# Score tiles of the second attention layer issued in pairs, with the 99-row products between them

## The chip, the cores and the metric

One core of one Trainium2 chip runs the whole program. The metric is device microseconds of one execution; the median of several is compared. Five engines work side by side, each in the order of its own queue, and wait for each other by semaphores: TensorE (PE; its weight loads are shown apart, as PEld), VectorE (DVE), ScalarE (ACT), GpSimd (POOL) and SyncE (SP), which issues the transfers.

## The reference

Two transformer layers on x of 2 x 1024 tokens by 128. The first has attention with 16 heads of 8, in which only the 16 largest scores of a row are kept and all others count as 0, beside a layer of 8 experts. The second, which the change concerns, has plain attention beside a linear layer on activations and weights rounded to four bits:

```
q, k, v = split into heads of (x @ W.T + b)          # 16 heads of 8 dimensions
energy = einsum('nhqd,nhkd->nhqk', q, k)
attn = softmax(energy / sqrt(8), axis=3)
out = einsum('nhql,nhld->nhqd', attn, v) @ Wo.T + bo
x = x + out + ffn(xn)
```

## The kernel before, in words

Attention goes by units: one head, one batch element and one half (512) of the queries. Each layer has 64 units and steps through slots; a slot works on three units at once, at different stages. `heads` calls the slots of layer 0, lets three of them overlap with the first of layer 1, and then the rest. The order of each engine's queue is written out by hand in that engine's `slot`; nothing reorders it later.

In a slot i of layer 1 (second layer) TensorE does this:

- `phase1(t)`, t = 0 to 3 (S0 to S3 below): the score tiles of unit i, 128 queries by 1024 keys each, from which VectorE takes the largest of each row (L1165). A tile lies in one of two buffers of PSUM, used in turn; `free_tenant` (L1434) lets a tile start when the row maximum of the tile two before it is done. From unit 8 on a tile is two products of 64 rows, one on partitions 0 to 63 of the array's rows, one on 64 to 127, for the two halves of the keys (L1424, L1426). For units 2 to 7 it is two products of 72 rows, one after the other (L1430, L1431).
- `rows` (L1508): GpSimd has turned the four row maxima of unit i - 1 into three bf16 parts (`subtrahends`, `split`); four small products turn them into three rows of PSUM, and ScalarE copies these under the queries (L868).
- `shift` (s0 to s7, L1522): the scores once more, transposed, 128 keys by 512 queries, with the row maximum taken off by three more rows: 99 rows in all. There are three buffers, the `ring`; product kc may start when ScalarE has taken the exponential (L862) of product kc - 3. In a slot, s3 to s7 are of unit i - 2, s0 to s2 of unit i - 1.
- `values` (L1561): exponentials by values, four products at a time, each on 32 columns of the array, all into one buffer `pv`. The first half needs the exponentials 0 to 3, the last half 4 to 7.
- `gather_pair` (L1571), in odd slots: ScalarE has copied `pv` of a pair of units to `ot` (L889), and four products with `fold` gather the 32-column strips. ScalarE copies the result (L884).
- `extra(i)` in 11 of the slots (4, 6, 10, 11, 13, 15, 23, 34, 36, 38, 48): other work of the layer, such as a transposition or a projection, which takes one of the two score buffers in turn as a tenant between the tiles 1 and 2. VectorE copies it out.

ScalarE's queue in a slot: exponentials 1 to 7 of unit i - 2 (after the second, in even slots, the copy of the gathered result), the copy of the rows, in odd slots the copy of `pv`, exponential 0 of unit i - 1.

Of the kernel before, what the change touches and what calls it, by code (L numbers as in the profile page):

```python
# [71 lines left out]
def build(nc, a, out):  # L72
    with ExitStack() as ctx:
# [216 lines left out]
        FIRST_KC, LAST_KC = range(KC // 2), range(KC // 2, KC)  # L290
# [33 lines left out]
        def place(s, lag, l=0):  # L324

            j = (s - lag) % TURN
            if l == 1:
                return j % 2, j // SLOTS, j % SLOTS // 2
            return j // SLOTS, j % SLOTS // 2, j % 2
# [19 lines left out]
        def running(i):  # L349
            return 0 <= i < UNITS  # L350
# [972 lines left out]
        def _(pe):  # L1323
# [80 lines left out]
            def attention(l, next_scores=None):  # L1404
                def scores(i, t):

                    k, x, half = place(i % TURN, 0, l)
                    g = i // TURN
                    if t == 0 and half == 0:
                        pe.wait_ge(s_ld[k][x][l], 64 * g + 64)  # L1410
                    cols = slice(half * CH + t * P, half * CH + (t + 1) * P)
                    if l == 0:
                        n = QT * i + t
                        if n >= 2:
                            pe.wait_ge(s_mr[0], n - 1)
                        to = S[t % 2]
                    else:
                        n = tenant(i, t)
                        free_tenant(n)
                        to = S[n % 2]  # L1420
                    if l == 1 and g > 0:
                        if t == 0 and half == 0:
                            pe.wait_ge(s_up[k][x], 32 * g)
                        pe.matmul(to[:, 0:CH], Qop[k][x][0:64, cols], Kop[k][x][0:64, 0:CH],  # L1424
                                  start=True, stop=True)
                        pe.matmul(to[:, CH:SEQ], Qup[k][x][64:128, cols], Kup[k][x][64:128, :],  # L1426
                                  start=True, stop=True).then_inc(s_S[1], 1)
                        return
                    q = Qop[k][x][0:QROWS, cols]
                    pe.matmul(to[:, 0:CH], q, Kop[k][x][0:QROWS, 0:CH], start=True, stop=True)  # L1430
                    pe.matmul(to[:, CH:SEQ], q, Kop[k][x][0:QROWS, CH:SEQ], start=True, stop=True) \  # L1431
                        .then_inc(s_S[l], 1)
# [61 lines left out]
                def rows(i):  # L1494

                    pe.wait_ge(s_sub[l], i + 1)
                    if l == 0 and i == 0:
                        pe.wait_ge(s_gTc, NCH)
                    if l == 1 and i == 0:
                        pe.wait_ge(s_moc, MOE_STEPS * EXPERTS)  # L1500
                        pe.wait_ge(s_E[0], KC * UNITS - 2)
                    if i >= 1:

                        pe.wait_ge(s_E[l], KC * i - 2)
                    for t in range(QT):
                        p = sub_p[:, t, :, :].rearrange("p a i -> p (a i)") if l == 0 else sub_p[:, t, 0, :]
                        n = XROWS if l == 0 else KROWS
                        m = pe.matmul(ring[2][XROW:n, t * P:(t + 1) * P], p, identb[:, :], start=True, stop=True)  # L1508
                    m.then_inc(s_thr[l], 1)
# [134 lines left out]
                def slot(i):  # L1644
                    s = i % TURN

                    def phase1(t):
                        if l == 0 and i in (UNITS, UNITS + 1):
                            next_scores(i - UNITS, t)
                        elif running(i) and not (l == 1 and i < 2):  # L1650
                            scores(i, t)

                    def lagged(lag, step, *what):

                        if running(i - lag):
                            step(i - lag, lag, *what)

                    def to_rows(j, lag):
                        rows(j)

                    def shift(j, lag, kc):
                        shifted(j, kc, *place(s, lag, l))

                    def mask(j, lag, kc):
                        masked(j, j % 2, kc, *place(s, lag, l))

                    def values(j, lag, kcs):
                        k, x, half = place(s, lag, l)
                        if l == 1:
                            weigh_pair(j, j % 2, k, x, kcs)  # L1670
                            return
                        weigh(j, j % 2, x, j // 2, kcs)

                    def ones(j, lag):
                        unchosen(j, j % 2)

                    def sums(j, lag):
                        gather(j)

                    if l == 0:  # L1680
                        e, m = (i - MOE_SHIFT) // TURN, (i - MOE_SHIFT) % TURN
                        now = 0 <= e < EXPERTS and m in MOE_SLOT
                        phase1(0)
                        lagged(2, mask, 2)
                        lagged(2, shift, 4)
                        lagged(3, sums)
                        lagged(2, mask, 3)
                        lagged(2, shift, 5)
                        lagged(3, ones)
                        phase1(1)  # L1690
                        if i == 1:
                            gathered()
                        lagged(2, mask, 4)
                        lagged(2, shift, 6)
                        lagged(2, mask, 5)
                        lagged(2, shift, 7)
                        if i in MID:
                            between(MID_AT[MID[i]], *MID[i], i)
                        else:
                            lagged(2, values, FIRST_KC)  # L1700
                        phase1(2)
                        lagged(2, mask, 6)
                        if i in MID:
                            pe.wait_ge(s_taken, MID_AT[MID[i]] + 1)
                            lagged(2, values, FIRST_KC)
                        lagged(1, to_rows)
                        lagged(2, mask, 7)
                        lagged(1, shift, 0)
                        lagged(1, shift, 1)
                        if now:  # L1710
                            expert(e, MOE_SLOT[m], i)
                        phase1(3)
                        lagged(1, mask, 0)
                        lagged(2, values, LAST_KC)
                        if now:

                            wait(pe, s_moc, e * MOE_STEPS + MOE_SLOT[m] + 1)
                        lagged(1, shift, 2)
                        lagged(1, mask, 1)
                        lagged(1, shift, 3)  # L1720
                    else:
                        lagged(2, shift, 3)
                        lagged(2, shift, 4)
                        phase1(0)
                        lagged(2, shift, 5)
                        phase1(1)
                        lagged(2, shift, 6)
                        lagged(2, shift, 7)
                        if i in EXTRA:
                            extra(i)  # L1730
                        lagged(2, values, FIRST_KC)
                        lagged(1, to_rows)
                        phase1(2)
                        lagged(2, values, LAST_KC)
                        lagged(1, shift, 0)
                        phase1(3)
                        lagged(1, shift, 1)
                        if s % 2 == 1 and running(i - 2):
                            gather_pair(i - 2)
                        lagged(1, shift, 2)  # L1740
                        if i == UNITS:
                            pe.wait_ge(s_m2[1], TENANTS)
                            pe.wait_ge(s_biased, 4)
                            for c in range(2):
                                values_out(bank[1 + 2 * c], 1, SECOND, range(QT * c, QT * c + QT), None, True, True)
                        if i == UNITS + 1:
                            tail_transposes(0)
                        if i == UNITS + 2:
                            tail_out(0)

                return slot, scores

            def tail_transposes(c):
# [48 lines left out]
```

## Time and profile before

| what | value |
|---|---|
| median of 3 runs | 1465.11 us (1461.48 to 1465.13) |
| the profiled execution | 1464.29 us, its span 1462.5 us |
| PE busy, share of the span | 1299.9 us, 89% |
| DVE busy | 1283.1 us, 88% |
| ACT busy | 1084.8 us, 74% |
| POOL busy | 759.0 us, 52% |

The busy shares are means over the whole program. The second attention layer alone takes about the last 450 us. The engines' busy time counts instructions from start to end, and products of TensorE overlap at their ends, so a PE that is shown as busy can still wait. How far the starts of two instructions lie apart says more than how long one takes.

### The profile page before, as it was taken

To read this page: it belongs to the slowest core of one execution; us is meant where nothing else is said; L and a number is where in the kernel's file an instruction comes from. 1 tells how busy PE (TensorE), PEld (TensorE's weight loads), DVE (VectorE), ACT (ScalarE), POOL (GpSimd) and SP (SyncE) were. 2 spreads that over 40 slices of the span, in tenths; PEclk is the share of its full clock that TensorE was granted. 3 is DMA by queue.
4 is the path that set the end of the run, shared out by engine and by line. 5 is a ranking of instruction groups with operands and counts; after the bars stand their busy time and mean duration, and the time that the engine had idled before them with its cause. 6 is when DMAs were issued, how large, how long until landed. Compare 5 with 4: busy or idle time off the path is not lost.

```text
span 1462.5 us, 26924 instructions
## 1 busy us (share of the span) xinstructions
PE 1299.9 (89%) x8959; PEld 547.6 (37%) x9064; DVE 1283.1 (88%) x1568; ACT 1084.8 (74%) x2166; POOL 759.0 (52%) x2111
## 2 busy tenths in 40 slices
PE   5398988898898989988889889888999999999998
PEld 3133433443333434434344334343433333433333
DVE  7799999999999999899999999993788888788773
ACT  3387778778777778778877877876666777677776
POOL 4657567567667567556768756754132223122121
PEclk9599999999999999999999999999999999999999
DMA  4300000000000000000001000000011121111100
GB/s 107 119 9 17 9 23 18 9 16 25 9 17 11 23 16 9 16 24 11 17 9 60 24 9 16 12 15 9 28 29 35 47 74 49 31 45 47 33 28 15
DMA packets 31314, 41.00 MB, mean 28 GB/s; under 512 B 5156, under 2 KB 15303, under 8 KB 31176
## 3 DMA queue, kind: packets, MB, share of 16 engines
q1 hardware_dynamic: 30664, 38.16, 8.5%
q0 software_dynamic: 512, 1.12, 0.3%
q8 instruction: 73, 1.20, 0.3%
q14 instruction: 65, 0.53, 0.1%
HBM read 25.89 MB, written 7.90 MB: 23 GB/s over the span
## 4 chain that ended last, share of the span: by engine, by line
PE 56%; ACT 25%; issue 9%; DVE 4%; another core or an unknown queue 2%; POOLq 1%; SPq 1%; POOL 1%; DMA 1%; DVEq 0%; ACTq 0%
ACT E L862 11%; PE ring L1522 11%; PE pv L1561 7%; PE pv L1545 7%; ACT u L851 7%; PE pv L1579 4%; PE ring L1529 4%; PE ring L1532 3%; PE S L1424 3%; PE S L1430 3%; PE S L1431 3%; PE pv L1592 2%; ACT ot L889 2%; ACT Qop L868 2%; PE ring L1640 2%
## 5 line engine op out<-in xcount | busy, mean ns | idle before, releaser
L862 ACT ACTIVATE E<-ring 128x512 f32<-128x512 f32 x1024 | 577.6, 612 | 172.6 <-PE ring L1532 72.4
L1522 PE MATMUL ring<-Qop,Kop 99*128 99x512 bf16 x1024 | 372.5, 390 | 78.0 <-ACT E L862 44.4
L1165 DVE TENSOR_REDUCE rowmax<-S 128x1 f32<-128x1024 f32 x256 | 307.1, 1220 | 92.5 <-PE S L1426 59.6
L667 POOL TENSOR_SCALAR u<-u 128x512 bf16<-128x512 bf16 x512 | 305.2, 613 | 138.2 <-PE ring L1532 103.4
L1156 DVE MAX8 top<-S 128x8 f32<-128x1024 f32 x256 | 312.5, 1221 | 40.8 <-PE S L1431 40.6
L851 ACT ACTIVATE u<-ring 128x512 bf16<-128x512 f32 x512 | 308.9, 604 | 34.3 <-PE ring L1522 32.2
L1175 DVE MATCH_REPLACE8 R<-top,S 128x1024 f32<-128x1024 f32 x256 | 310.2, 1212 | 0.0
L1169 DVE MAX8 top<-R 128x8 f32<-128x1024 f32 x256 | 308.9, 1207 | 0.0
L1522 PEld LDWEIGHTS ring<-Qop,Kop 99*128 99x128 bf16 x1024 | 97.1, 99 | 371.1 <-ACT E L862 161.9
L1529 PE MATMUL ring<-Qop,second 102*128 102x512 bf16 x512 | 198.3, 387 | 0.1
L1532 PE MATMUL ring<-u,neg_ident 128*128 128x512 bf16 x407 | 157.5, 387 | 0.0
L1545 PE MATMUL pv<-E,Vst 128*32 128x512 f32 x1024 | 138.1, 612 | 2.8 <-ACT parts_q L964 2.0
L1430 PE MATMUL S<-Kop,Qop 72*128 72x512 bf16 x288 | 112.8, 392 | 20.7 <-DMA Kop<-k_d 10.7
L868 ACT CAST Qop<-ring 6x512 bf16<-6x512 f32 (+1 forms) x128 | 73.9, 577 | 54.9 <-PE ring L1508 53.6
L639 POOL TENSOR_SCALAR sub<-rowmax 128x4 f32<-128x4 f32 x64 | 25.7, 402 | 168.3 <-DVE rowmax L1165 168.2
L1431 PE MATMUL S<-Kop,Qop 72*128 72x512 bf16 x288 | 111.9, 389 | 0.0
L1579 PE MATMUL pv<-fold,ot 128*128 128x9 f32 x512 | 67.8, 260 | 26.0 <-ACT ot L889 26.0
L1426 PE MATMUL S<-u 64*128 64x512 bf16 x224 | 86.6, 387 | 0.0
L1424 PE MATMUL S<-Kop,Qop 64*128 64x512 bf16 x224 | 86.6, 386 | 0.0
L1579 PEld LDWEIGHTS pv<-fold,ot 128*128 128x128 f32 x512 | 61.9, 191 | 56.2 <-ACT ot L889 56.2
L706 POOL TENSOR_TENSOR o_nat<-res,rden 128x64 f32<-128x64 f32 x32 | 9.4, 295 | 130.6 <-DVE rden L1195 130.6
L889 ACT COPY ot<-pv 128x512 f32<-128x512 f32 x96 | 57.6, 600 | 25.7 <-PE pv L1561 25.7
(244 smaller groups left out, 1619.0 us busy)
## 6 DMA issues: line engine op xcount, KB each, us to landing
Qop<-q_d SPq DMA_DIRECT2D x64, 144.0 KB
Kop<-k_d SPq DMA_DIRECT2D x192, 48.0 KB
yT<-in_L_ffn_W_dram SPq DMA_DIRECT2D x16, 256.0 KB, 4.4
u<-Qop SPq DMA_DIRECT2D x28, 128.0 KB, 2.4
k_d<-parts_k SPq DMA_DIRECT2D x4, 768.0 KB, 4.3
q_d<-parts_q SPq DMA_DIRECT2D x12, 256.0 KB, 4.7
u<-Kop SPq DMA_DIRECT2D x28, 64.0 KB, 3.4
out_dram<-x_sb SPq DMA_DIRECT2D x4, 256.0 KB, 2.7
```

What stands on the lines that cost most here:

```text
L667: pool.tensor_scalar(u[:, par, kc, :], u[:, par, kc, :], 1.0, 0.0, ALU.min, ALU.max).then_inc(s_ones[l], 1)
L851: act.activation(u[:, par, kc, :], ring[kc % 3][:, :], ACT.Relu, scale=-STEEP).then_inc(s_mask[l], 1)
L862: act.activation(E[:, par, kc, :], ring[kc % 3][:, :], ACT.Exp).then_inc(s_E[l], 1)
L1156: dve.max(top[:, par, t, 0:8], S[t % 2][:, :]).then_inc(s_m1[0], 1)
L1165: dve.tensor_reduce(rowmax[:, par, t:t + 1], S[n % 2][:, :], AX_X, ALU.max).then_inc(s_m2[1], 1)
L1169: dve.max(top[:, par, t, 8:16], R[:, t % 2, :]).then_inc(s_m2[l], 1)
L1175: dve.match_replace(R[:, t % 2, :], top[:, par, t, 0:8], S[t % 2][:, :], LOW).then_inc(s_mr[l], 1)
L1522: pe.matmul(ring[kc % 3][:, :], Kop[k][b][0:KROWS, kc * P:(kc + 1) * P], Qop[k][b][0:KROWS, half * CH:(half + 1) * CH], start=True, stop=True,
L1529: pe.matmul(ring[kc % 3][:, :], second[0:XROWS, :], Qop[k][b][0:XROWS, half * CH:(half + 1) * CH], start=False, stop=False, skip_group_che ...
L1532: pe.matmul(ring[kc % 3][:, :], neg_ident[:, :], u[:, par, kc, :], start=False, stop=True, skip_group_check=True).then_inc(s_A[l], 1)
L1545: m = pe.matmul(pv[32 * j:32 * j + 32, :], Vst[b][:, kc, :], E[:, par, kc, :], start=(kc < 4), stop=(kc >= 4), skip_group_check=True)
L1579: m = pe.matmul(pv[:, t * VW:(t + 1) * VW], ot[:, t * P:(t + 1) * P], fold[:, 0:VW], start=True, stop=True)
```

## The change

Six lines of TensorE's queue in layer 1 change place; no instruction is added or taken away, and the queues of the other engines keep their order.

```diff
                         lagged(2, shift, 4)
                         phase1(0)
+                        phase1(1)
                         lagged(2, shift, 5)
-                        phase1(1)
                         lagged(2, shift, 6)
-                        lagged(2, shift, 7)
+                        lagged(2, values, FIRST_KC)
                         if i in EXTRA:
                             extra(i)
-                        lagged(2, values, FIRST_KC)
+                        lagged(2, shift, 7)
                         lagged(1, to_rows)
                         phase1(2)
+                        phase1(3)
                         lagged(2, values, LAST_KC)
                         lagged(1, shift, 0)
-                        phase1(3)
                         lagged(1, shift, 1)
```

TensorE's queue at the end of an even slot and the start of the next, before (S0 and S1 are the two score buffers, ring0 to ring2 the three of the shifted products, Qop and Kop with two digits the operands of a head; in brackets the semaphores waited for: max21 the row maxima, E1 the exponentials, rows1 the copied rows):

```order
L1424 MATMUL S0<-Kop00,Qop00 128x512 [waits max21]
L1426 MATMUL S0<-u 128x512
L1561 MATMUL pv<-E,Vst1 32x512 [waits E1]
L1561 MATMUL pv<-E,Vst1 32x512 x3
L1522 MATMUL ring0<-Qop11,Kop11 128x512 [waits E1,rows1]
L1424 MATMUL S1<-Kop00,Qop00 128x512 [waits max21]
L1426 MATMUL S1<-u 128x512
L1522 MATMUL ring1<-Qop11,Kop11 128x512 [waits E1]
L1522 MATMUL ring2<-Qop11,Kop11 128x512 [waits E1]
L1522 MATMUL ring0<-Qop11,Kop11 128x512 [waits E1]
L1522 MATMUL ring1<-Qop11,Kop11 128x512 [waits E1]
```

The same place in the changed kernel:

```order
L1424 MATMUL S0<-Kop00,Qop00 128x512 [waits max21]
L1426 MATMUL S0<-u 128x512
L1424 MATMUL S1<-Kop00,Qop00 128x512 [waits max21]
L1426 MATMUL S1<-u 128x512
L1561 MATMUL pv<-E,Vst1 32x512 [waits E1]
L1561 MATMUL pv<-E,Vst1 32x512 x3
L1522 MATMUL ring0<-Qop11,Kop11 128x512 [waits E1,rows1]
L1522 MATMUL ring1<-Qop11,Kop11 128x512 [waits E1]
L1522 MATMUL ring2<-Qop11,Kop11 128x512 [waits E1]
L1522 MATMUL ring0<-Qop11,Kop11 128x512 [waits E1]
L1522 MATMUL ring1<-Qop11,Kop11 128x512 [waits E1]
```

The tile in buffer S1 has moved from between the first and the second shifted product to ahead of the last half of the values, so that five shifted products stand in a row (in the slots before a pair is gathered; else the gathering stands after the second).

TensorE's queue from the first score tile of a slot to the row products (L1508), before:

```order
L1424 MATMUL S0<-Kop00,Qop00 128x512 [waits up00,max21,ld001]
L1426 MATMUL S0<-u 128x512
L1522 MATMUL ring2<-Qop01,Kop01 128x512 [waits E1]
L1424 MATMUL S1<-Kop00,Qop00 128x512 [waits max21]
L1426 MATMUL S1<-u 128x512
L1522 MATMUL ring0<-Qop01,Kop01 128x512 [waits E1]
L1522 MATMUL ring1<-Qop01,Kop01 128x512 [waits E1]
L1561 MATMUL pv<-E,Vst1 32x512 [waits E1,rv1,V1]
L1561 MATMUL pv<-E,Vst1 32x512 x3
L1508 MATMUL ring2<-identb,sub_p 3x128 [waits E1,sub1]
```

And in the changed kernel:

```order
L1424 MATMUL S0<-Kop00,Qop00 128x512 [waits up00,max21,ld001]
L1426 MATMUL S0<-u 128x512
L1424 MATMUL S1<-Kop00,Qop00 128x512 [waits max21]
L1426 MATMUL S1<-u 128x512
L1522 MATMUL ring2<-Qop01,Kop01 128x512 [waits E1]
L1522 MATMUL ring0<-Qop01,Kop01 128x512 [waits E1]
L1561 MATMUL pv<-E,Vst1 32x512 [waits E1,rv1,V1]
L1561 MATMUL pv<-E,Vst1 32x512 x3
L1522 MATMUL ring1<-Qop01,Kop01 128x512 [waits E1]
L1508 MATMUL ring2<-identb,sub_p 3x128 [waits E1,sub1]
```

The second tile has come ahead of the sixth shifted product, and the eighth (ring1) has gone behind the first half of the values. In the 11 slots with a tenant it stands right behind that half.

## Rows read from the trace of the kernel before

**Rows 1.** The page: span, and the granted clock in 40 slices

```profile
span 1462.5 us, 26924 instructions
...
PEclk9599999999999999999999999999999999999999
```

**Rows 2.** Waits, 1010 to 1450 us: who waited for whom, total, times, longest

```profile
PEld ring L1522 <- ACT E L862: 65.0, 195, 1.0
...
PEld ring L1508 <- POOL sub_p L627: 12.0, 21, 1.8
```

**Rows 3.** Timeline of PE, slot without gathering: start, length, instruction, idle before

```profile
1204.33 0.39 PE L1508 MATMUL ring<-identb,sub_p 128*3 128x128 bf16 x4
1204.65 0.39 PE L1424 MATMUL S<-Kop,Qop 64*128 64x512 bf16 x1
...
1204.97 1.06 PE L1561 MATMUL pv<-E,Vst 128*32 128x512 f32 x8
1205.97 0.39 PE L1522 MATMUL ring<-Qop,Kop 99*128 99x512 bf16 x1
1206.29 0.39 PE L1424 MATMUL S<-Kop,Qop 64*128 64x512 bf16 x1
...
1206.61 0.82 PE L1522 MATMUL ring<-Qop,Kop 99*128 99x512 bf16 x3
1207.69 0.39 PE L1522 MATMUL ring<-Qop,Kop 99*128 99x512 bf16 x1 [0.25 <-ACT E L862]
...
1209.51 1.07 PE L1561 MATMUL pv<-E,Vst_up 128*32 128x512 f32 x8
1210.42 0.39 PE L1508 MATMUL ring<-identb,sub_p 128*3 128x128 bf16 x4
...
1212.05 0.39 PE L1522 MATMUL ring<-Qop,Kop 99*128 99x512 bf16 x1
```

**Rows 4.** Timeline of PE, the slot after it, with gathering

```profile
1212.92 0.97 PE L1571 MATMUL pv<-fold,ot 128*128 128x18 f32 x8
1213.74 0.81 PE L1522 MATMUL ring<-Qop,Kop 99*128 99x512 bf16 x3
...
1218.77 0.39 PE L1522 MATMUL ring<-Qop,Kop 99*128 99x512 bf16 x1
```

**Rows 5.** Timeline of ACT in the same two slots

```profile
1206.39 4.18 ACT L862 ACTIVATE E<-ring 128x512 f32<-128x512 f32 x8 [1.06 <-PE ring L1522]
...
1212.19 0.59 ACT L889 COPY ot<-pv 128x512 f32<-128x512 f32 x1 [0.77 <-PE pv L1561]
1212.67 1.09 ACT L862 ACTIVATE E<-ring 128x512 f32<-128x512 f32 x2
1214.15 0.60 ACT L862 ACTIVATE E<-ring 128x512 f32<-128x512 f32 x1 [0.39 <-PE ring L1522]
...
1214.75 2.58 ACT L862 ACTIVATE E<-ring 128x512 f32<-128x512 f32 x5
```

**Rows 6.** Timeline of DVE: a row maximum, and the copy of slot 36's tenant

```profile
1205.08 1.23 DVE L1165 TENSOR_REDUCE rowmax<-S 128x1 f32<-128x1024 f32 x1 [0.27 <-PE S L1426]
...
1257.57 1.22 DVE L1111 COPY yT<-S 128x1024 f32<-128x1024 f32 x1
```

**Rows 7.** Timeline of PE around the tenant of slot 36

```profile
1252.14 0.39 PE L1522 MATMUL ring<-Qop,Kop 99*128 99x512 bf16 x1
...
1256.43 1.09 PE L1472 MATMUL S<-ident,o_nat 128*128 128x128 f32 x8
1257.46 1.07 PE L1561 MATMUL pv<-E,Vst 128*32 128x512 f32 x8
```

**Rows 8.** Groups of PE, 1018.1 to 1443.2 us: count, busy, mean ns, idle before

```profile
L1508 PE MATMUL ring<-identb,sub_p 128*3 128x128 bf16 x248 | 24.2, 220 | 1.5 <-POOL sub_p L627 1.5
L1430 PE MATMUL S<-Kop,Qop 72*128 72x512 bf16 x22 | 8.6, 393 | 0.0
```

**Rows 9.** Weight loads of line 1424: duration in ns, min, median, max

```profile
L1424 PEld LDWEIGHTS S<-Kop,Qop x224: 92/92/93, 1061.0 to 1438.5; 64*128 64x128 bf16 x112
```

## The prediction

> **What bounds the kernel now.** The change touches one queue, that of TensorE (PE), and only in the second attention layer, so that stretch is what I read. First the page: the span is 1462.5 us, and the granted clock in the second half is the full one (nines, 2.4 GHz) [rows 1]; clock is not at issue. Then the waits from 1010 to 1450 us: the longest of those of PE's own queue is its shifted score products (weight loads) waiting for ScalarE's exponentials, 65.0 us in 195 waits; 12.0 us go to the row products waiting for GpSimd [rows 2]. So PE is nearly full, and where it stands still it waits for ScalarE. Then the timeline of two neighbouring slots [rows 3, 4], which shows how. I name the products of a slot as the code has them: s0 to s7 the shifted products of 99 rows (L1522), S0 to S3 the four score tiles (each two products of 64 rows side by side), vF and vL the first and last half of the values (L1561), R the row products (L1508), G the gathering after a pair (L1571, every second slot). From s0 to s0 the slot without G takes 1212.05 - 1205.97 = 6.08 us, the one with G 1218.77 - 1212.05 = 6.72; 12.80 a pair.
>
> **Prices read from these rows.** Starts of products of one kind follow each other by (0.82 - 0.39) / 2 = 0.215 us (three shifted ones) [rows 3]. Where the tile changes it is 0.32: s0 to S3 (1205.97 to 1206.29), S3 to s1, R to S2, S2 to vL [rows 3]. So a change of tile costs 0.105. vF to R (both of the narrow tile) takes 0.91, vL to s0 takes 1.00: the same step again. G to s2 takes 0.82 [rows 4]. An exponential starts 0.42 after its shifted product (1206.39 against 1205.97), lasts 0.60, and 0.05 later the product that reuses its bank may start; a stream of them comes every 0.49 (two in 1.09, one 0.60 long) [rows 5]. Where the copy of a gathered result stands between exponentials 2 and 3, it is 0.60 (1214.15 to 1214.75) [rows 5].
>
> With these the slot before comes out: s0 at 0, S3 0.32, s1 0.64, s2 0.86, s3 1.07, exponential 1 from 1.07 to 1.67, so s4 at 1.72 (row: 1207.69), S0 2.04, s5 2.36, S1 2.68, s6 3.00, s7 3.22, vF 3.54, R 4.45, S2 4.77, vL 5.09, s0 at 6.09. The row says 6.08.
>
> **The change part by part.** (1) Score tiles in pairs. Of ten changes of tile in a slot four go (S0, S1 and S2, S3 stand together). That is 0.42 us of PE. (2) s7 stands between vF and R instead of before vF: two changes of tile come, narrow to full and back, 0.21. Net a slot's PE work falls by 0.21. (3) What stands between s0 and s4 goes too. Before, S3 filled the hole while ScalarE worked on exponentials 0 and 1; now nothing does. The other engines' queues keep their order.
>
> The trace has no two 64-row pairs in direct succession. Nearest rows: 0.215 where the tile stays, 0.32 where it changes. I take 0.215, since succession within one tile is what it is; I exclude a value below 0.215, since no row of 512 columns has one. The upper end costs 0.105 twice a slot.
>
> Here the Trainium skill speaks against the change: TensorE: Matmul & The Clock Gate, Part 3, says a weight load overlaps running products only where the row group differs. S1 loads into the rows that S0 is using, so by the rule its load (92 ns at L1424, [rows 9]) would stand bare, twice a slot in 56 slots: 10.3 us, and the sum below would be 1485 in place of 1475. For shifted products, which share all their rows, the spacing of 0.215 above shows loads hidden, so the trace does not bear the rule out for that tile; it has no such case for the 64-row one.
>
> *Slot without G, after:* s0 0, s1 0.215, s2 0.43. s3 needs exponential 0 (0.42 to 1.02): 1.07. s4 needs exponential 1 (0.91 to 1.51): 1.56. Then S0 1.88, S1 2.10, s5 2.42, s6 2.63 (exponential 3 ends near 2.5), vF 2.95, s7 3.95, R 4.27, S2 4.59, S3 4.81, vL 5.13 (exponential 7 runs 4.37 to 4.97, in time), s0 at 6.13. The slot goes from 6.08 to 6.13: +0.045. The switches saved are eaten: s4 comes only 0.16 earlier though S3 (two steps of 0.32) has gone from before it.
>
> *Slot with G, after:* G needs the copy of pv, which ends 0.73 after s0 (1212.19 + 0.59 against 1212.05) [rows 5], so G stays at 0.87 (row: 1212.92); before, S3 and s1 filled that time, now s1 alone does. s2 1.69, s3 1.91, s4 2.12, S0 2.44, S1 2.66, s5 2.98. s6 needs exponential 3: exponential 2 at 2.10, 3 at 2.70, ended 3.30, so s6 3.35. vF 3.67, s7 4.67, R 4.99, S2 5.31, S3 5.53, vL 5.85 (exponential 7 ends at 5.69), s0 at 6.85. From 6.72: +0.125.
>
> **What else could wait.** VectorE's row maximum starts 0.43 after its score tile (1205.08 against 1204.65) and takes 1.23 [rows 3, 6]. In the slot without G: S0's starts at 2.31, S1's ends at 4.7; S3 wants 4.81. A margin of 0.1: where VectorE has a step in between as long as the copy of 1.22 us in [rows 6], S3 and all behind it come about 0.3 later. GpSimd's numbers for R are released earlier than now, as S3 comes before vL, which takes some of the 12.0 us of [rows 2] away. I set these two against each other: nothing.
>
> Slots with a tenant (the extra work of the second score buffer, 11 of them). S3 takes the buffer after the tenant, so it waits until VectorE has copied it, and now vL and s0 are queued behind S3. In slot 36 the tenant takes 1.09 and its copy starts 0.05 later and takes 1.22 [rows 6, 7]. After: tenant 4.67 (vF 3.67 + 1.00), S3 4.67 + 1.09 + 0.05 + 1.22 + 0.05 = 7.08, vL 7.40, s0 8.40. Before, S3 came after vL and s0: the tenant at 4.29 (1256.43, s0 at 1252.14), vF at 5.32 (1257.46) [rows 7], then by the prices R 6.23, S2 6.55, vL 6.87, s0 7.87. So +0.53. With the same working the larger tenants cost up to 0.7, those that now wait for VectorE, since the tenant stands 1.0 later than before, 0.1 or nothing; over the 11 I take 4.9. Bounds: 0 and 11 x 0.7 = 7.7.
>
> First turn (units 2 to 7). There a score tile is two full-array products of 72 rows [rows 8]; no tile changes around it, so (1) saves little, (2) costs 0.21, and S3's two steps of 0.215 leave a hole that is bounded as above: by the same replay about +0.45 for each of three slots, 0.25 for the one at the border, 1.6 in sum. Bounds 0 and 2.
>
> **Sum.** 248 row products, four a slot, are 62 slots [rows 8], which I sorted by the distance of their row products in the timeline: 21 plain with G x 0.125 = 2.6; 19 plain without x 0.045 = 0.9; 4 without G of 6.40 us (GpSimd late now, S3 late then) and 3 that VectorE sets, 0; 4 of the first turn 1.6; 11 with a tenant 4.9. Together +10.0 us. The profiled execution took 1464.29 (span 1462.5 and 1.8 around it), so 1474.3; it lies 0.8 under the median of the runs, 1465.11, so I say 1475.
>
> **The rivals.** *The switches decide:* if PE's own queue is the bound, and ScalarE, which has idle time, gets far enough ahead that no hole opens at s3, s4, s6 and G, each of 56 slots would win the 0.21 net, 11.8 us, and the first turn lose 1: about 1454. For it: all those switches are real in the rows. Against: the row of s4 already ends an idle of 0.25 on ScalarE, and exponential 0 can't get ahead of s0, which it reads; s4 has to wait for the one after it. The rival holds from the point where s4 needs no wait; 8%. *Little happens:* tenants and first turn cost nothing, since VectorE had been late there, and only the plain 3.5 remain: 1469; 14%. *Pairs don't stream:* the second of a pair costs a full 0.32, 0.105 x 2 x 56 = 11.8 more: about 1486. 16%. The Trainium skill's rule on weight loads, told above, would be one cause. That leaves 62% for the forecast, with its own range 1469 to 1481.
>
> **How the numbers follow.** Faster and slower begin 0.3% (4.4 us) from 1465.1, about what a measurement of this kernel can tell. Faster: the switches, 0.08. Same: little happens, 0.14. Slower: the forecast, and pairs that don't stream, 0.78. The range from 1464 to 1487 leaves out the first rival and the far ends of the bounds.
>
> **What would show it.** Slots from s0 to s0 of about 6.13 and 6.85; s3 and s4 each with idle time ended by ScalarE's E, G with idle time ended by the copy of pv (ot); S1's start 0.215 after S0's; in tenant slots the second score tile of the later pair with a wait for VectorE. Two slots at 5.9 and 6.5 would prove the first rival; S1 0.32 after S0 the third. I am wrong if PE's waits for E shrink.

## The result and the profile after

The changed kernel takes 1475.13 us (median of 10 runs, 1468.71 to 1478.8) against 1465.12 (10 runs, 1461.48 to 1468.38). The ratio is 1.0063, with a 95% interval from 1.0048 to 1.0078: slower, and the interval is clear of 1. Forecast were 1475 and "slower".

The profiled execution took 1475.61 us, its span 1473.8. First the page of the changed kernel, the lines that answer to [rows 1] and to the table of busy times:

```profile
span 1473.8 us, 26924 instructions
...
PE 1301.9 (88%) x8959; PEld 533.9 (36%) x9064; DVE 1276.8 (87%) x1568; ACT 1088.2 (74%) x2166; POOL 759.4 (52%) x2111
...
PEclk9699999999999999999999999999999999999999
```

PE is as busy as before in a longer span. So no work came; waiting came. The waits from 1010 to 1460 us (who waited for whom: total, times, longest):

```profile
PEld ring L1522 <- ACT E L862: 114.2, 202, 1.0
...
PEld pv L1571 <- ACT ot L889: 20.5, 31, 0.7
...
PEld ring L1508 <- POOL sub_p L627: 1.6, 5, 0.7
```

The shifted products wait 114.2 us for exponentials where they waited 65.0 [rows 2], and the gathering now waits for the copy of `pv` in 31 slots. The row products' wait for GpSimd has gone from 12.0 us [rows 2] to 1.6. These sums are of weight loads, and they overstate what PE lost: the wait for exponentials alone has grown by 49.2 us, the span by 11.3. The starts tell what was lost. The timeline of PE over two neighbouring slots, which answers to [rows 3, 4] (start, length, instruction, idle before):

```profile
1212.12 0.82 PE L1522 MATMUL ring<-Qop,Kop 99*128 99x512 bf16 x3
1213.19 0.88 PE L1522 MATMUL ring<-Qop,Kop 99*128 99x512 bf16 x2 [0.26 <-ACT E L862]
1214.01 0.39 PE L1424 MATMUL S<-Kop,Qop 64*128 64x512 bf16 x1
...
1214.23 0.38 PE L1424 MATMUL S<-Kop,Qop 64*128 64x512 bf16 x1
...
1214.55 0.60 PE L1522 MATMUL ring<-Qop,Kop 99*128 99x512 bf16 x2
1215.08 1.07 PE L1561 MATMUL pv<-E,Vst_up 128*32 128x512 f32 x8
1216.08 0.39 PE L1522 MATMUL ring<-Qop,Kop 99*128 99x512 bf16 x1
1216.40 0.39 PE L1508 MATMUL ring<-identb,sub_p 128*3 128x128 bf16 x4
1216.71 0.39 PE L1424 MATMUL S<-Kop,Qop 64*128 64x512 bf16 x1
...
1217.25 1.07 PE L1561 MATMUL pv<-E,Vst_up 128*32 128x512 f32 x8
1218.25 0.60 PE L1522 MATMUL ring<-Qop,Kop 99*128 99x512 bf16 x2
1219.02 1.07 PE L1571 MATMUL pv<-fold,ot 128*128 128x18 f32 x8 [0.17 <-ACT ot L889]
1219.94 0.81 PE L1522 MATMUL ring<-Qop,Kop 99*128 99x512 bf16 x3
```

The names are those of the prediction. s0 to s2 start at 1212.12; s3 stands at 1213.19, 1.07 later, after an idle of 0.26 that an exponential ended. The second tile follows the first after 0.22 (1214.01, 1214.23). From s0 to s0 the slot without gathering takes 1218.25 - 1212.12 = 6.13 us. The one with gathering before it began at 1205.26 and took 6.85 (6.86 by the rounded starts). Forecast were 6.13 and 6.85; before they were 6.08 and 6.72.

Slot by slot, from the s0 of slot 2 to that of slot 64, before it is 423.67 us and after it 432.71: 9.0 of the 11.3 us between the two spans. Most of the rest (1.8 us) lies ahead of it; 1.45 of that is there at the first row products of the second layer already, before any moved instruction of a full slot, and so is scatter between two executions.

### The profile page after: what moved, and what is told of

Same layout as the page of the kernel before. It is cut to its first block, busy times and chain, and to the rows that moved or that the text cites. A ratio compares the mean times of both kernels' runs of the same rounds, so it can differ in the third digit from the quotient of the medians.

```text
span 1473.8 us, 26924 instructions
## 1 busy us (share of the span) xinstructions
PE 1301.9 (88%) x8959; PEld 533.9 (36%) x9064; DVE 1276.8 (87%) x1568; ACT 1088.2 (74%) x2166; POOL 759.4 (52%) x2111
## 4 chain that ended last, share of the span: by engine, by line
PE 59%; ACT 25%; issue 7%; DVE 4%; another core or an unknown queue 1%; POOL 1%; SPq 1%; DMA 1%; POOLq 1%; DVEq 0%
PE ring L1522 12%; ACT E L862 10%; PE pv L1561 9%; PE pv L1545 7%; ACT u L851 7%; PE S L1424 4%; PE pv L1579 4%; PE ring L1529 3%; ACT ot L889 3%; PE S L1430 3%; PE ring L1532 3%; PE S L1431 2%; PE pv L1571 2%; PE ring L1640 2%; PE pv L1592 2%
## 5 line engine op out<-in xcount | busy, mean ns | idle before, releaser
L1522 PE MATMUL ring<-Qop,Kop 99*128 99x512 bf16 x1024 | 366.3, 389 | 81.4 <-ACT E L862 45.5
L1165 DVE TENSOR_REDUCE rowmax<-S 128x1 f32<-128x1024 f32 x256 | 303.0, 1214 | 102.8 <-PE S L1426 67.7
L1424 PE MATMUL S<-Kop,Qop 64*128 64x512 bf16 x224 | 69.6, 382 | 3.8 <-DVE xnT L1109 1.4
L1529 PEld LDWEIGHTS ring<-Qop,second 102*128 102x128 bf16 x512 | 55.2, 108 | 48.2 <-ACT u L851 3.4
```

The source lines that it names most:

```text
L1165: dve.tensor_reduce(rowmax[:, par, t:t + 1], S[n % 2][:, :], AX_X, ALU.max).then_inc(s_m2[1], 1)
L1522: pe.matmul(ring[kc % 3][:, :], Kop[k][b][0:KROWS, kc * P:(kc + 1) * P], Qop[k][b][0:KROWS, half * CH:(half + 1) * CH], start=True, stop=True,
L1529: pe.matmul(ring[kc % 3][:, :], second[0:XROWS, :], Qop[k][b][0:XROWS, half * CH:(half + 1) * CH], start=False, stop=False, skip_group_che ...
```

## The experiments

Each is the second layer's queue of TensorE in another order; X is the tenant, G the gathering. The kernel before is

`s3 s4 S0 s5 S1 s6 s7 X vF R S2 vL s0 S3 s1 G s2`

and the changed one

`s3 s4 S0 S1 s5 s6 vF X s7 R S2 S3 vL s0 s1 G s2`.

The theory is that ScalarE's exponentials and its copy of `pv` open holes after s0, and that what stands in them, not the number of tile changes, decides. The rival is that PE's own work decides, and the move of s7, which adds two changes of tile, made the loss. "Slots" below are plain ones from s0 to s0, without gathering and with; such a stretch has the number of the slot whose s0 it begins with, a tenant that of the slot it is issued in.

**The first pair alone.**

```diff
                         phase1(0)
+                        phase1(1)
                         lagged(2, shift, 5)
-                        phase1(1)
                         lagged(2, shift, 6)
```

> Only the first two score tiles are put together (S0 S1 s5 s6 s7 tenant vF R S2 vL s0 S3 s1); two changes of tile go from each slot, nothing else moves. Theory of the holes (ScalarE's exponentials set s3, s4, s6, s7, and what stood in the waits is what counts): s7 still waits for exponential 4 in both kinds of slot, at 3.22 and 3.85 after s0, so the slots stay at 6.08 and 6.72, and the time at 1465, within 2 us. Rival (PE's own work sets the time, and the move of s7 with its two changes of tile is what made the changed kernel slow): a slot wins 0.21, slots of 5.87 and 6.51, about 1453.

Measured: slots of 6.05 and 6.72; 1463.22 us, ratio 0.9987 (0.9974 to 1.0001). Two changes of tile, 0.21 us, are gone from every slot and 0.03 is won in one of the two kinds. PE's timeline in this kernel:

```profile
1208.57 0.39 PE L1522 MATMUL ring<-Qop,Kop 99*128 99x512 bf16 x1 [0.26 <-ACT E L862]
1208.89 0.39 PE L1424 MATMUL S<-Kop,Qop 64*128 64x512 bf16 x1
...
1209.12 0.38 PE L1424 MATMUL S<-Kop,Qop 64*128 64x512 bf16 x1
...
1209.43 1.00 PE L1522 MATMUL ring<-Qop,Kop 99*128 99x512 bf16 x3
1210.36 1.07 PE L1561 MATMUL pv<-E,Vst_up 128*32 128x512 f32 x8
```

Three shifted products in a row take 0.81 or 0.82 from the first start to the last end where nothing holds them; here it is 1.00, and vF starts 0.93 after s5. The tile changes are saved, and s7 stands for exponential 4 in their place. The rival's 1453 is out.

**The second pair alone.**

```diff
                         phase1(2)
+                        phase1(3)
                         lagged(2, values, LAST_KC)
                         lagged(1, shift, 0)
-                        phase1(3)
                         lagged(1, shift, 1)
```

> Only the last two score tiles are put together (S0 s5 S1 s6 s7 tenant vF R S2 S3 vL s0 s1); s7 stays where it was. Theory of the holes: two changes of tile go, but s3, s4 and the gathering stand bare: slots of 6.15 and 6.94, 0.28 more in two slots than before, with the tenants' waits about 1476, slower than before and no faster than the changed kernel. Rival (the move of s7 is what costs): a slot wins 0.21, about 1453.

Measured: slots of 6.14 and 6.93; 1474.6 us, ratio 1.0053 (1.0036 to 1.0069). Two tile changes fewer than before, s7 where it was, and nearly the whole loss is there. So the move of s7 is not what made the changed kernel slow. PE's timeline, from the s0 of a slot with gathering over the next:

```profile
1206.48 0.60 PE L1522 MATMUL ring<-Qop,Kop 99*128 99x512 bf16 x2
1207.26 1.07 PE L1571 MATMUL pv<-fold,ot 128*128 128x18 f32 x8 [0.17 <-ACT ot L889]
...
1213.41 0.82 PE L1522 MATMUL ring<-Qop,Kop 99*128 99x512 bf16 x3
1214.49 0.88 PE L1522 MATMUL ring<-Qop,Kop 99*128 99x512 bf16 x2 [0.26 <-ACT E L862]
...
1219.56 0.60 PE L1522 MATMUL ring<-Qop,Kop 99*128 99x512 bf16 x2
```

The waits at the gathering and at s3 are those of the changed kernel. The plain slots make 5.4 of the 8.2 us that this profile lost from slot 2 to 64 (423.67 to 431.89), and some 3 belong to a fallen clock in slots 11 and 13, which the last section tells of. So the total is not made of the same parts as that of the changed kernel; the plain slots carry the reading.

**All but the second pair.**

```diff
                         phase1(0)
+                        phase1(1)
                         lagged(2, shift, 5)
-                        phase1(1)
                         lagged(2, shift, 6)
-                        lagged(2, shift, 7)
+                        lagged(2, values, FIRST_KC)
                         if i in EXTRA:
                             extra(i)
-                        lagged(2, values, FIRST_KC)
+                        lagged(2, shift, 7)
```

> The change without its second pair: S0 S1 s5 s6 vF tenant s7 R S2 vL s0 S3 s1. Theory of the holes: S3 is back between s0 and s1 and s7 no longer waits, so slots of 6.07 and 6.63 by the replay: 0.1 less than before in two slots, and tenants that needn't wait for VectorE; about 1461. The second pair alone then makes the changed kernel slow. Rival (the move of s7 is what costs): S0's pairing gives 0.21 and s7's move takes 0.21, so 1465 at the best, and with the waits of the changed kernel's s3 and s4 still there 1470 or more.

Measured: slots of 6.19 and 6.76; 1467.62 us, ratio 1.002 (1.0007 to 1.0032). The replay's 6.07 and 6.63 missed by 0.12. The rows of this kernel show where:

```profile
1212.30 0.39 PE L1522 MATMUL ring<-Qop,Kop 99*128 99x512 bf16 x1
1212.62 0.39 PE L1508 MATMUL ring<-identb,sub_p 128*3 128x128 bf16 x4
1212.93 0.39 PE L1424 MATMUL S<-Kop,Qop 64*128 64x512 bf16 x1
...
1213.37 1.07 PE L1561 MATMUL pv<-E,Vst_up 128*32 128x512 f32 x8
```

vL starts 0.44 after S2, not 0.32: it waits for exponential 7, which can't be done before s7 + 0.42 + 0.60 + 0.05 = 1213.37. I had left that wait out. In the changed kernel S3 stands there and covers it. So the parts don't add: s7 behind vF costs unless a second tile (S3) stands between S2 and vL to fill the time, and S3 can't stand there and after s0 as well. This run does not fit either of the numbers expected; with the wait counted the theory gives 6.18 and 6.74.

**The changed kernel, gathering behind s2.**

```diff
                         lagged(1, shift, 1)
+                        lagged(1, shift, 2)
                         if s % 2 == 1 and running(i - 2):
                             gather_pair(i - 2)
-                        lagged(1, shift, 2)
```

> The changed kernel with one more move: the gathering of a pair goes behind s2 instead of behind s1, so that s2 stands in the time in which ScalarE copies pv. Theory of the holes: the slot with gathering goes from 6.85 to about 6.5, the other stays at 6.13; some 30 slots, about 1464 to 1466. Rival (the gathering's wait is not on the path, since ScalarE's later exponentials set the slot anyway): 6.85 stays, about 1475.

Measured: slots of 6.13 and 6.45; 1465.52 us, ratio 1.0002 (0.9987 to 1.0016). One product moved into the wait for the copy of `pv` gives back 0.40 in each slot with gathering, and the kernel is level with the one before, though the clock fell in slots 11 and 13 of its profile. The wait is on the path.

**Shorter exponentials, in both orders.** The edit is the same in the changed kernel and in the one before; half the columns of each exponential of the second layer are left out.

```diff
-                    act.activation(E[:, par, kc, :], ring[kc % 3][:, :], ACT.Exp).then_inc(s_E[l], 1)
+                    w = CH if l == 0 else CH // 2
+                    act.activation(E[:, par, kc, 0:w], ring[kc % 3][:, 0:w], ACT.Exp).then_inc(s_E[l], 1)
```

> The changed kernel with half the columns left out of every exponential of the second layer, so that ScalarE's part of the chain is about 0.25 shorter for each; to be set against the kernel before with the same cut. Theory of the holes: without the waits at s3 and s4 the saved changes of tile show in the slot without gathering: about 5.65, 0.2 below the other kernel's; the slot with gathering still waits for the copy of pv, about 6.7, 0.2 above the other's. Rival (the holes are no matter, pairs or s7's place are slow in themselves): the slot without gathering stays above the other kernel's too.

> The kernel before with half the columns left out of every exponential of the second layer, the counterpart of the changed kernel with the same cut. Theory of the holes: the slot without gathering is bound by PE's own work and by GpSimd's numbers for R, about 5.86; the one with gathering about 6.47. The changed kernel with this cut then lies 0.2 below in the first and 0.2 above in the second. Rival (holes are no matter): both slots below the changed kernel's.

Measured: slots of 5.70 and 6.67 in the changed order, 5.87 and 6.47 in the order before. This is the sharpest of the tests. Take ScalarE's length away, and the same edit that costs 0.045 in the slot without gathering wins 0.17 there, close to the 0.21 of the tile changes; in the slot with gathering, whose copy of `pv` was left whole, it costs 0.20 still. PE's timeline of the changed order with short exponentials:

```profile
1364.22 1.53 PE L1523 MATMUL ring<-Qop,Kop 99*128 99x512 bf16 x5
1365.68 0.39 PE L1425 MATMUL S<-Kop,Qop 64*128 64x512 bf16 x1
...
1369.93 0.60 PE L1523 MATMUL ring<-Qop,Kop 99*128 99x512 bf16 x2
1370.70 1.07 PE L1572 MATMUL pv<-fold,ot 128*128 128x18 f32 x8 [0.17 <-ACT ot L890]
```

(The edit adds a line, so lines behind it are numbered one higher.) s0 to s4 take 1.53 from the first start to the last end, against 1213.19 + 0.88 - 1212.12 = 1.95 with full exponentials and 0.39 + 4 x 0.215 = 1.25 without any wait. Of the hole of 0.70 there is 0.28 left; the gathering waits 0.17 as before. In the order before, with the same short exponentials, the s0 of three slots in turn:

```profile
1359.40 0.39 PE L1523 MATMUL ring<-Qop,Kop 99*128 99x512 bf16 x1
...
1365.27 0.39 PE L1523 MATMUL ring<-Qop,Kop 99*128 99x512 bf16 x1
...
1371.74 0.39 PE L1523 MATMUL ring<-Qop,Kop 99*128 99x512 bf16 x1
```

The total times of the two, 1456.12 and 1452.02 (the second from two runs only), come from different sets of runs, at ratios of 0.9946 (0.9926 to 0.9966) and 0.9902 (0.9873 to 0.993) to the kernel before. The intervals overlap, so the totals alone don't say which order is faster here; in the two profiles, slots 2 to 64 take 415.2 in the changed order and 412.1 in the order before.

**Tenant slots with S3 behind s0, as before.**

```diff
                         phase1(2)
-                        phase1(3)
+                        if i not in EXTRA:
+                            phase1(3)
                         lagged(2, values, LAST_KC)
                         lagged(1, shift, 0)
+                        if i in EXTRA:
+                            phase1(3)
```

> The changed kernel, but in the 11 slots with a tenant S3 stays behind s0, as before. If S3's wait for the tenant's copy is what those slots cost (and what lets the clock fall in slot 13), tenant slots of 8.4 go to 7.7, the slot after them rises by 0.1 to 0.2, slot 13 goes from 8.90 to about 7.3, and the time to about 1468. Rival (the tenants cost by standing behind vF, not by S3): 8.4 stays and 1475 with it.

Measured: the tenant slots of the 8-product kind go from 8.41 to 7.67, the slot after them from 6.13 to 6.29, slot 13 from 8.90 to 7.38; 1467.41 us, ratio 1.0031 (1.0013 to 1.0048). So S3's wait behind the tenant is what the tenant slots cost. The 1.5 us of slot 13 are the clock's (last section), and one profile can't show that this edit brought it back. The rows in the changed kernel, slot 36, PE and then DVE:

```profile
1263.60 1.09 PE L1472 MATMUL S<-ident,o_nat 128*128 128x128 f32 x8
...
1265.16 0.39 PE L1424 MATMUL S<-Kop,Qop 64*128 64x512 bf16 x1
...
1266.01 0.39 PE L1424 MATMUL S<-Kop,Qop 64*128 64x512 bf16 x1 [0.47 <-DVE yT L1111]
...
1266.33 1.06 PE L1561 MATMUL pv<-E,Vst 128*32 128x512 f32 x8
```

```profile
1264.73 1.23 DVE L1111 COPY yT<-S 128x1024 f32<-128x1024 f32 x1 [0.60 <-PE S L1472]
```

The copy ends at 1265.96 and S3 starts 0.05 later, at 1266.01, with vL and s0 queued behind it. The slot began at 1258.92, so S3 is at 7.09; the prediction had 7.08.

**The kernel before, first pair, gathering behind s2.** `s3 s4 S0 S1 s5 s6 s7 X vF R S2 vL s0 S3 s1 s2 G`

> The kernel before with the first two tiles together and the gathering behind s2; S3 stays between s0 and s1. Theory of the holes: the time of the copy of pv is filled by S3, s1 and s2, s3 and s4 need not wait, and s7 waits for exponential 4 until 3.46 only; slots of 6.05 and 6.32, about 0.4 less than before for each of some 30 slots with gathering, about 1452. Rival (ScalarE's exponentials after the copy set that slot, so it gains at most the 0.2 that the first pair saves there): 6.05 and 6.5, about 1458.

Measured: slots of 6.05 and 6.31, as the theory has it; 1457.39 us, ratio 0.9952 (0.9933 to 0.9971). The time expected from them was 1452: I had multiplied 0.4 by some 30 slots, but the slots with a tenant and those that VectorE sets win nothing (7.85 both times in that of slot 36, 8.75 both times in that of slot 13), which leaves about 20.

**S3 one place later, R behind S2.** `s3 s4 S0 S1 s5 s6 s7 X vF S2 R vL s0 s1 S3 s2 G`

> S0 S1 s5 s6 s7 tenant vF S2 R vL s0 s1 S3 s2 gathering: S3 one place later, so that exponential 1 starts sooner, and R behind S2, since GpSimd's numbers come later with S3. Theory of the holes: s4 at 1.56 instead of 1.72 and s7 at 3.03 instead of 3.22; slots of 5.9 and 6.3, about 1447 to 1450. Rival (GpSimd's numbers for R, which come 2.25 after the last row maximum, set the slot without gathering): it stays at 6.05 or more, about 1452 or above the one with R ahead of S2.

> The same order with the tenant ahead of vF, once more, on the same chip as its sister with the tenant behind vF: about 1452 if this chip is like the other.

Measured: slots of 5.85 and 6.26; 1452.03 us, ratio 0.9924 (0.99 to 0.9949), and again 1453.48, 0.9924 (0.9899 to 0.9949). The plain slots are the theory's to 0.05. The time is 2 us above the forecast: again I had counted a gain for slots that have none. The tenants of slots 13 and 15 even cost 0.17 more than in the order above (8.75 to 8.92, 8.82 to 8.99), and in one of the two profiles the clock fell in two tenant slots (last section).

**The same, with the tenant behind vF.** `s3 s4 S0 S1 s5 s6 s7 vF X S2 R vL s0 s1 S3 s2 G`

> The order S0 S1 s5 s6 s7 vF S2 R vL s0 s1 S3 s2 gathering, with the tenant behind vF as the change has it. Theory of the holes: the plain slots stay at 5.85 and 6.26; the tenants that waited for VectorE ahead of vF need not wait now (slots 11, 13 and 21 with tenants: 8.9, 9.0 and 8.85 go to about 8.3, 8.3 and 7), and PE does not idle so long that its clock falls there; 3 to 5 us less than with the tenant ahead of vF, about 1447 to 1449. Rival (VectorE's queue sets these slots, wherever the tenant stands): the same time, about 1452.

Measured: 1444.3 us, ratio 0.988 (0.9841 to 0.9919), beside the sister's 1453.48 on the same chip. The plain slots are unchanged (5.85 and 6.26), the two tenants that the expectation puts at 8.9 and 9.0 (they stand in slots 13 and 15; the numbers there are two lower) fall from 8.92 and 8.99 to 7.93 and 7.99, that of slot 23 from 7.26 to 7.13 (the expectation's 8.85 is from a profile in which the clock fell there), and those that had no wait for VectorE win as well (7.98 to 7.57 in slot 4). The medians lie 9.2 apart, about double the 3 to 5 us expected. In the two profiles slots 2 to 64 account for 6.45 of it (409.0 to 402.55); they lie 5.9 apart already at the s0 of slot 2, and what the edit has to do with that part is not shown. It beats the kernel before by 1.2% and the changed one by more: two of its moves, the first pair and the tenant's place, are those of the change; it leaves the second pair out, puts S3 where ScalarE is awaited, and has R behind S2 and the gathering behind s2. Its timeline, PE, from s0 to s0 of a slot without gathering:

```profile
1194.97 0.61 PE L1522 MATMUL ring<-Qop,Kop 99*128 99x512 bf16 x2
1195.51 0.39 PE L1424 MATMUL S<-Kop,Qop 64*128 64x512 bf16 x1
...
1195.83 1.10 PE L1522 MATMUL ring<-Qop,Kop 99*128 99x512 bf16 x3
...
1200.82 0.60 PE L1522 MATMUL ring<-Qop,Kop 99*128 99x512 bf16 x2
```

s0 and s1, then the tile S3, then s2 to s4. The tile delays s1 no more, so exponential 1 can start sooner, and it still stands in the hole: s4 starts 1.57 after s0 (1195.83 + 1.10 - 0.39 against 1194.97), where it was 1.72 in the kernel before.

## Why the prediction was right, and where its terms were off

The plain slots came as worked out. The kind without gathering measures 6.13 (forecast 6.13), that with gathering 6.85 (6.85): 19 plain slots of the first kind lost 0.88 us together (forecast 0.9), the ones of the second 0.14 each (0.125; forecast 2.6 in sum, measured 2.8 for 20 of them and 0.4 for the last). The mechanism is shown by the experiments: the second pair alone has the loss, the first pair alone has none, and with shorter exponentials the sign in the slot without gathering turns.

The price that the trace of before did not have, a 64-row pair behind another, was taken as 0.215, and it is 0.22. The rival that pairs don't stream falls with it. Here are the loads and products of two successive tiles in the changed kernel:

```profile
1207.68 0.09 PEld L1424 LDWEIGHTS S<-Kop,Qop 64*128 64x128 bf16 x1 [0.42 <-issue]
...
1207.69 0.39 PE L1424 MATMUL S<-Kop,Qop 64*128 64x512 bf16 x1
1207.69 0.39 PE L1426 MATMUL S<-u 64*128 64x512 bf16 x1
1207.70 0.10 PEld L1424 LDWEIGHTS S<-Kop,Qop 64*128 64x128 bf16 x1
1207.70 0.10 PEld L1426 LDWEIGHTS S<-u 64*128 64x128 bf16 x1
...
1207.91 0.38 PE L1424 MATMUL S<-Kop,Qop 64*128 64x512 bf16 x1
```

The loads of the second tile are recorded from 1207.70 to 1207.80, beside the products of the first (1207.69 to 1208.08) on the same rows. The record alone proves little, since the first tile's own load (1207.68 to 1207.77) stands beside its own products too. The starts decide: with a load of 0.09 standing bare they would lie 0.31 apart, and they lie 0.22 apart, as for shifted products. The Trainium skill, TensorE: Matmul & The Clock Gate, Part 3, lets a load overlap running products only where the row groups differ; the paragraph ahead of it, under The mechanism, also names a load to the background weight buffer. By the rule read alone 10 us more were to be paid; the spacing speaks against it for this tile, and whether that buffer is the way these loads take no run here shows. What the Trainium skill's TensorEngine Tiling (Array Packing) says under Tiling Modes, that a change of tiling mode drains the engine, agrees with the 0.32 of [rows 3] against 0.22 here. The step is real, but in this kernel it is mostly paid out of time in which PE would have waited: with the first pair alone, 0.21 of it went and 0.03 was won.

The terms that were off:

- The tenants were to cost 4.9 us and cost 2.6. Where the tenant had not waited for VectorE before, the working held: slots 4, 6, 11, 36, 38 and 48 lost 0.64, 0.64, 0.43, 0.56, 0.71 and 0.71, and slot 34, whose tenant had waited 0.28, lost 0.33. But the four that had stood waiting for a row maximum for 0.68 to 0.98 us gained, where I took a loss of 0.1 or nothing: slot 10 0.37, slot 13 0.11, slot 15 0.17, slot 23 0.79 (7.09 to 6.30). The tenant stands behind vF now, and vF fills the time of that wait. The prediction names the later place and gives it no gain; that term had the wrong sign. The last experiment, which moves only the tenant behind vF, shows the gain again.
- "3 that VectorE sets, 0" was +1.3. Two of the three went as one would have it, slot 8 by -0.49 (PE's wait for GpSimd's numbers at R went from 0.87 to 0.43) and slot 11 by +0.14. Slot 13 went from 7.23 to 8.90. That step failed, and with it the prediction's "clock is not at issue": some 1.5 of the 1.67 are a fallen clock, told of in the last section.
- The four slots of 6.40, set to 0, gave back 0.12 each.
- The first turn, 1.6 forecast, measured 1.5.

The errors of these terms nearly cancel: 10.0 forecast, 9.0 measured over the stretch. The median agrees with 1475 to 0.1 us, and part of that is luck; the runs scatter over 10 us. What the prediction can claim is the slots.

## What to carry to other kernels

When two engines hand work to each other, read the start times around each hand-over and ask what the waiting engine does meanwhile: an instruction that looks costly in its place (here a score tile with a change of tile on both sides) may cost nothing, because it stands in a wait, and grouping it elsewhere saves its overhead and opens the wait. A replay of one slot, from five or six prices read from the trace, told the plain slots to about 0.05 us as long as every wait was in it; where one was left out, the replay missed by 0.12. A gain per slot must be multiplied by the slots that have that shape, not by all.

## What the runs showed of the hardware that was not expected

The clock of TensorE fell in a single slot of the second layer. The windows of the changed kernel around slot 13 (stretch, its length, then busy time of PE, PEld, DVE, ACT and POOL, the granted clock, the transfers):

```profile
1108.00:1112.50 4.50, 3.50 (x23) 1.46 (x23) 3.12 (x4) 3.12 (x7) 1.34 (x5) 1.00 0.31 89
...
1113.00:1116.50 3.50, 3.50 (x15) 0.49 (x11) 2.35 (x2) 2.03 (x4) 0.00 (x0) 0.51 0.28 72
```

```profile
1110.40 1.07 PE L1571 MATMUL pv<-fold,ot 128*128 128x18 f32 x8 [0.17 <-ACT ot L889]
1111.32 0.59 PE L1522 MATMUL ring<-Qop,Kop 99*128 99x512 bf16 x2
1112.42 0.39 PE L1522 MATMUL ring<-Qop,Kop 99*128 99x512 bf16 x1 [0.52 <-ACT E L862]
```

From 1113.0 to 1116.5 the granted clock is 0.51, the lower of the two levels. Just before, PE had stood still for 0.53 us on a tenant's copy (at 1108.31, ahead of S3), 0.17 on the copy of `pv` and 0.52 on an exponential. Slot 11 has the same three waits and kept the full clock, at 7.38; so slot 13 paid some 1.5 us for the clock. With only the second pair changed both slots came to 8.86, with 0.54 granted from 1097 to 1100 and 0.50 from 1113.5 to 1116.5; with the gathering moved they came to 8.88 and 8.95. With S3 behind s0 in tenant slots both took 7.38 and the clock stayed at 1.00.

Over all profiles: in the four orders that have S3 right behind S2 in tenant slots (the changed kernel, the second pair alone, the gathering moved, the short exponentials in the changed order) the clock fell in five of the eight slots 11 and 13, in the nine other profiles in none of eighteen. So the fall goes with the short waits that the second pair adds there, and it can cost more than their length. But the order does not decide it alone. "S3 one place later" was profiled twice; both times PE stood still for 1.60 us on a row maximum ahead of the tenant of slot 10 and for 1.08 ahead of that of slot 23. In the one profile the clock then fell (0.50 from 1075 to 1078 and from 1167.5 to 1170), and the two stretches took 10.49 and 8.85; in the other it did not, and they took 8.96 and 7.26. What decides it stays open; so does how much of the scatter of the runs, 1468.71 to 1478.8, comes from it.
